# A graph layer on one core: two row statistics go from VectorE to ScalarE, and most due slots change

## The chip, the cores and the metric

The kernel runs on one core of a Trainium2 chip. The metric is the device time of one execution in microseconds; the kernel before takes 8865.19 us, the median of 3 runs (8860.37 to 8870.42).

## The reference

The input x is 50000 rows of 256 values (the channels), with 12500 edges. Each row is normalised, passed through a ReLU, and goes through one graph layer whose result is added to x:

```python
h = jnp.maximum(_layernorm(x, axis=-1), 0.0)
x = x + _L0_gnn_ref(h, edge_index, ...)
# in the layer, with x now h:
h_local = elu((agg + x) + gat_b)                 # agg: attention sums over the edges, 4 heads of 64
h_local = _layer_norm(h_local, ln_local_g, ln_local_b)
perm = argsort(deg + deg_noise)                  # rows in the order of their degree
y = _mamba(x[perm], ...)                         # in_proj, conv of 4 taps, silu, softplus,
                                                 # a recurrence with 16 states, gate, out_proj
h_attn = _layer_norm(x + y[inv], ln_global_g, ln_global_b)
gate = sigmoid(h_local @ wl.T + h_attn @ wg.T)
h = gate * h_local + (1.0 - gate) * h_attn
ff = relu(h @ ff1_w.T + ff1_b) @ ff2_w.T + ff2_b
return _layer_norm(h + ff, ln2_g, ln2_b)
```

So there are four row normalisations. The kernel calls them p (of the input), l (of the local branch, after the ELU), a (of the attention branch) and f (of the output).

## The kernel before

A first phase (some 1000 us) sorts the rows by degree and sums over the edges into a table in memory; the change doesn't touch it. The second phase, `periods`, is a software pipeline over 98 chunks of 512 rows. A period has 16 slots. In slot s the recurrence of a group of 16 channels with 16 states goes one step down the pipeline:

- ScalarE writes exp(dt * A) for the next slot into HS, which has two buffers (line 1234; two ACTIVATEs of 128x512, called a(s) for slot s). It waits for VectorE's product of two slots back.
- GpSimd multiplies DXR by BB into DB for two slots ahead (line 1089; called DB(s)). DB has three buffers, so it waits for the scan of three slots back.
- VectorE runs two scans (line 1553), a copy of the last states (1557) and the product with CC into GS (1563).
- TensorE sums four slots of GS into PSY (line 1402; y0 to y3), and SyncE loads DTR and DXR three slots ahead.

All else is side work: every step has a place in the tables `AT_DVE`, `AT_ACT`, `AT_POOL`, `AT_SP`, `AT_PE` and `USES`. A value v means slot v mod 16 of the period v // 16 after (or before, if negative) the chunk's own. An engine's `slot` function does the recurrence's part first and then, in the order of the code, whatever is due in that slot. Each queue is in order, and steps wait for each other by counting semaphores (`Placed`, `Steps`). TensorE's steps in `USES` share three PSUM banks, and `free_bank` waits until the last user of a bank has been read.

The steps that matter here, with the names used below:

- st_x (line 1538) and ag_x (1543): VectorE's bn_stats and bn_aggr, four each of 128x256 rows, for x = p, l, a, f.
- ln_x (`norm`, lines 1193 to 1205): ScalarE's Ln, Exp, a negation and four products of one column.
- ap_x: ScalarE's four ACTIVATEs of 128x256 that apply the normalisation (1261, 1273, 1287, 1248); their results are relu, nrL, nrA0 and nrA1, nr0 and nr1.
- exp and elu: ScalarE's Exp of the two halves of the local branch (1302), then VectorE's two scalar_tensor_tensor of 128x512 (1602).
- h0T, hLT, hAT: transposes by TensorE, each copied out by ScalarE. in0 to in3: in_proj; cv0 and cv1: convolution; dbc, dt0, dt1: the small projections; gate0 and gate1; ff1, ff2; out0 and out1: out_proj; hg0 and hg1: input of the ELU.
- tanh (1355) on ScalarE; gm and hh (1616, 1622) on VectorE: the gate. silu and tanh each have a table load before and one after.
- sp, sq on ScalarE (1211 to 1224) and pick on VectorE (1630, 1633): the softplus. yv0 and yv1 (1571): VectorE's product that reads PSY.
- gx: GpSimd's copy of four indices and four indirect DMAs that gather a chunk of x; ga: the same from the table; out: the scatter of the result; fg, fo, xb, diff, loc, dt, dtx: products and sums on GpSimd.

Of the kernel before, what the change touches and what calls it, by code (L numbers as in the profile page):

```python
# [24 lines left out]
P = 128  # L25
D = 256
# [7 lines left out]
SUB = CH // P  # L34
# [58 lines left out]
def build(nc, a, out):  # L93
# [10 lines left out]
    with ExitStack() as ctx:  # L104
        ctx.enter_context(nc.allow_non_contiguous_dma(reason="vectors by channel, a few hundred words each"))

        def sb(name, shape, dt=F32, c=ctx):
            return c.enter_context(nc.sbuf_tensor(name, shape, dt))
# [721 lines left out]
        NG = D // DPG  # L830
# [7 lines left out]
        def group(s):  # L838
# [59 lines left out]

        AT_DVE = dict(st_p=-20, pick0=-6, pick1=-4, yv0=10, yv1=16, rden=3, elu=16, st_l=16, st_a=17, gm=25, st_f=29,
                      hh=25)
        AT_ACT = dict(ln_p=-17, ap_p=-16, h0T0=-14, h0T1=-14, xcp0=-12, xcp1=-12, z0=-11, z1=-11, silu=-9, rd=-8,
                      sp0=-7, sq0=-7, sp1=-5, sq1=-4, exp=15, ln_l=16, ap_l=17, hLT0=18, hLT1=18, ln_a=17, ap_a=17,
                      hAT0=19, hAT1=19, tanh=24, f0=25, f1=26, f2=26, f3=27, ln_f=29, ap_f=30)
        AT_POOL = dict(gx=-24, dt0=-6, dt1=1, ga=-1, loc=6, diff=24, xb=22, fg=31, fo=31, out=35, dtx0=-6, dtx1=1)
        AT_SP = dict(rd=-7, bc=-3, st0=-3, st1=4)
        AT_PE = dict(y0=4, y1=9, y2=13, y3=16, D0=2, D1=12)
        USES = dict(h0T0=(-14, 1), h0T1=(-14, 0), in0=(-13, 1), in1=(-12, 0), in2=(-11, 2), in3=(-11, 1), cv0=(-11,
                    0), cv1=(-11, 1), dbc=(-9, 1), dt0=(-7, 2), dt1=(-6, 0), hg0=(13, 0), hg1=(14, 2), hLT0=(18, 2),  # L910
                    hLT1=(18, 1), out0=(16, 1), out1=(16, 2), hAT0=(18, 0), hAT1=(18, 2), gate0=(21, 2), gate1=(21,
                    0), ff1_0=(25, 1), ff1_1=(25, 0), ff1_2=(25, 1), ff1_3=(26, 2), ff2_0=(27, 1), ff2_1=(27, 2))
# [15 lines left out]
        ])  # L928
        a_dve = Placed(sem, "a_dve", [
            (AT_DVE["yv0"], "yv0"), (AT_DVE["yv1"], "yv1"), (AT_DVE["rden"], "den rden"), (AT_DVE["st_f"], "st_f ag_f"),  # L930
            (AT_DVE["st_p"], "st_p ag_p"), (AT_DVE["st_a"], "st_a ag_a"), (AT_DVE["elu"], "elu0 elu1"),
            (AT_DVE["st_l"], "st_l ag_l"), (AT_DVE["pick0"], "series0 pick0"), (AT_DVE["gm"], "gm0 gm1"),
            (AT_DVE["hh"], "h0 h1"), (AT_DVE["pick1"], "series1 pick1"),
        ])
        a_pool = Placed(sem, "a_pool", [
# [6 lines left out]
        def per_slot(*names):  # L942
# [117 lines left out]
        def _(pool):  # L1060
# [18 lines left out]
            def slot(c, m, s, on, was):  # L1079
# [38 lines left out]
                if due(at, s, on):  # L1118
                    cc = c - at // NG
                    if not first(cc):  # L1120
                        pool.wait_ge(s_out, cc * (16 * SUB))
                    alone(pool)
                    a_pool.done(nc.gpsimd.tensor_copy(idx_o[:, :].rearrange("p (s o) -> p s o", o=1),
                                                      perm[:, :, bass.ds(cc, 1)]), "idx_o")
                    a_pool.wait(pool, cc, "fo")
                    a_pool.wait(pool, cc, "idx_o")
# [60 lines left out]
        def _(act):  # L1187
# [38 lines left out]
            def slot(c, m, s, on, was):  # L1226
# [163 lines left out]
        def _(pe):  # L1390
# [22 lines left out]
            def free_bank(u, c, on, was):  # L1413

                bank = USES[uses[u]][1]
                for earlier, had, cc in ((uses[:u], on, c), (uses[u:], was, c - 1)):
                    for what in reversed(earlier):
                        k = USES[what][0] // NG
                        if USES[what][1] == bank and -k in had:
                            steps, name = freed[what]  # L1420
                            steps.wait(pe, cc - k, name)
                            return

            def slot(c, m, s, on, was):
                for p in range(NG // TILES):
# [7 lines left out]
                for u, what in enumerate(uses):  # L1433
# [6 lines left out]
                    free_bank(u, c, on, was)  # L1440
# [89 lines left out]
        def _(dve):  # L1530
# [15 lines left out]
            def slot(c, m, s, on, was):  # L1546
# [118 lines left out]
```

## Time and profile before

| | |
|---|---|
| median of the runs | 8865.19 us |
| the profiled execution | 8860.56 us, span 8858.5 us |
| first phase and filling | about the first 1100 us of the span |
| VectorE | 8091.9 us busy, 91% of the span |
| GpSimd | 6877.0 us, 78% |
| TensorE matmul | 7171.4 us, 81% |
| ScalarE | 6119.3 us, 69% |
| granted TensorE clock, mean | 0.896 |

The first eighth of the span is the first phase, in which few engines work. What matters is the steady part: from 1100 us on each period is like the one before it.

### The profile page before, as it was taken

To read this page: it belongs to the slowest core of one execution; us is meant where nothing else is said; L and a number is where in the kernel's file an instruction comes from. 1 tells how busy PE (TensorE), PEld (TensorE's weight loads), DVE (VectorE), ACT (ScalarE), POOL (GpSimd) and SP (SyncE) were. 2 spreads that over 40 slices of the span, in tenths; PEclk is the share of its full clock that TensorE was granted. 3 is DMA by queue.
4 is the path that set the end of the run, shared out by engine and by line. 5 is a ranking of instruction groups with operands and counts; after the bars stand their busy time and mean duration, and the time that the engine had idled before them with its cause. 6 is when DMAs were issued, how large, how long until landed. Compare 5 with 4: busy or idle time off the path is not lost.

```text
span 8858.5 us, 124845 instructions
## 1 busy us (share of the span) xinstructions
PE 7171.4 (81%) x26004; PEld 3706.3 (42%) x26004; DVE 8091.9 (91%) x13369; ACT 6119.3 (69%) x11880; POOL 6877.0 (78%) x4252
## 2 busy tenths in 40 slices
PE   7933388888888888888888888888888888888886
PEld 4721144444444444444444444444444444444443
DVE  8889499999999999999999999999999999999996
ACT  3510277777777777777777777777777777777775
POOL 4623488888888888888888888888888888888885
PEclk8755589999999999999999999999999999999998
DMA  7222355555555555555555555555555555555553
GB/s 296 72 22 26 68 153 162 154 157 152 151 161 154 155 155 147 162 152 158 152 149 162 154 156 153 150 160 154 156 155 147 162 153 156 154 149 161 154 155 89
DMA packets 674945, 1292.22 MB, mean 146 GB/s; under 512 B 97886, under 2 KB 112243, under 8 KB 674064
## 3 DMA queue, kind: packets, MB, share of 16 engines
q1 hardware_dynamic: 584296, 1086.78, 42.7%
q0 software_dynamic: 79968, 193.14, 8.9%
q8 instruction: 256, 4.19, 0.2%
q14 instruction: 625, 5.12, 0.2%
q10 hardware_dynamic: 9800, 2.99, 0.2%
HBM read 1057.38 MB, written 225.79 MB: 145 GB/s over the span
## 4 chain that ended last, share of the span: by engine, by line
PE 41%; DVE 20%; issue 14%; ACT 10%; POOL 1%; DMA 1%; DVEq 1%; ACTq 0%; SPq 0%; POOLq 0%
DVE HS L1553 11%; PE PSW L1507 8%; PE PSW L1513 8%; PE PSY L1402 4%; PE PSW L1471 4%; PE PSW L1474 4%; PE PSW L1480 4%; PE PSW L1465 4%; PE PSW L1501 2%; PE PSW L1524 2%; PE PSW L1519 2%; DVE st_f L1538 2%; DVE st_a L1538 2%; DVE LV L1602 1%; DVE st_l L1538 1%
## 5 line engine op out<-in xcount | busy, mean ns | idle before, releaser
L1089 POOL TENSOR_TENSOR DB<-DXR,BB 128x1024 f32<-128x1024 f32 x1568 | 3670.6, 2362 | 765.5 <-DVE HS L1553 378.8
L1553 DVE TENSOR_TENSOR_SCAN HS<-HS,last_h,DB 128x512 f32<-128x512 f32 x3136 | 3857.8, 1276 | 188.5 <-ACT HS L1234 109.9
L1234 ACT ACTIVATE HS<-DTR,a_rep 128x512 f32<-128x512 f32 x3136 | 2035.5, 685 | 167.3 <-DVE GS L1563 125.4
L1563 DVE TENSOR_TENSOR GS<-HS,CC 128x1024 f32<-128x1024 f32 x1568 | 1909.0, 1217 | 0.9
L1480 PE MATMUL PSW<-HAT,ff_w 128*128 128x512 f32 x1568 | 755.0, 615 | 102.1 <-ACT F L1378 93.0
L1402 PE MATMUL PSY<-GS,sel_y 128*32 128x512 f32 x6272 | 778.0, 605 | 43.9 <-issue 26.7
L1501 PE MATMUL PSW<-ident,H 128*128 128x128 f32 x784 | 192.3, 427 | 671.8 <-ACT RS L1287 601.6
L1507 PE MATMUL PSW<-H0T,in_w 128*128 128x512 f32 x1568 | 720.6, 602 | 6.2 <-ACT H0T L1296 5.4
L1495 PE MATMUL PSW<-ff_w,F 128*128 128x256 f32 x3136 | 709.3, 379 | 0.0
L1513 PE MATMUL PSW<-XCP,conv_d 128*128 128x512 f32 x1568 | 689.3, 592 | 0.0
L1495 PEld LDWEIGHTS PSW<-ff_w,F 128*128 128x128 f32 x3136 | 580.9, 190 | 70.8
L1129 POOL DMA_INDIRECT out_x<-OUT,idx_o x392 | 393.4, 1004 | 197.3 <-issue 150.8
L1076 POOL DMA_INDIRECT X<-in_x,idx x392 | 403.2, 1029 | 180.5 <-POOL idx L1169 90.7
L1480 PEld LDWEIGHTS PSW<-HAT,ff_w 128*128 128x128 f32 x1568 | 275.7, 190 | 569.0 <-issue 396.5
L1076 POOL DMA_INDIRECT AG<-agg_table,idx x392 | 398.2, 1016 | 103.9 <-issue 65.8
L1501 PEld LDWEIGHTS PSW<-ident,H 128*128 128x128 f32 x784 | 153.6, 224 | 752.7 <-issue 690.7
L1513 PEld LDWEIGHTS PSW<-XCP,conv_d 128*128 128x128 f32 x1568 | 296.9, 189 | 376.4 <-issue 376.1
L1507 PEld LDWEIGHTS PSW<-H0T,in_w 128*128 128x128 f32 x1568 | 290.6, 196 | 373.0 <-issue 365.5
L424 POOL DMA_INDIRECT agg_table<-esum,eidx x98 | 163.8, 1671 | 359.5 <-ACT esum L522 196.9
L1402 PEld LDWEIGHTS PSY<-GS,sel_y 128*32 128x32 f32 x6272 | 166.3, 110 | 652.4 <-issue 445.6
L1196 ACT ACTIVATE rs_f<-mv_f,eps_c 128x4 f32<-128x4 f32 x98 | 29.2, 298 | 592.4 <-DVE mv_f L1543 592.4
L1449 PE MATMUL PSW<-out_w,YV 128*128 128x256 f32 x1568 | 380.6, 385 | 42.6 <-DVE YV L1571 42.6
(219 smaller groups left out, 14445.3 us busy)
## 6 DMA issues: line engine op xcount, KB each, us to landing
DTR<-dt_rows SPq DMA_DIRECT2D x1568, 256.0 KB, 3.5
DXR<-dx_rows SPq DMA_DIRECT2D x1568, 256.0 KB, 3.9
agg_table<-zeros SPq DMA_DIRECT2D x98, 520.0 KB, 8.6
dt_rows<-DT SPq DMA_DIRECT2D x196, 256.0 KB, 2.0
dx_rows<-DTX SPq DMA_DIRECT2D x196, 256.0 KB, 2.3
BB<-bc_rows SPq DMA_DIRECT2D x196, 256.0 KB, 3.8
CC<-bc_rows SPq DMA_DIRECT2D x196, 256.0 KB, 4.8
X<-in_x,idx POOLq DMA_INDIRECT x392
```

The source lines that it names most:

```text
L1076: return nc.gpsimd.indirect_dma_start(dst, None, table, bass.IndirectOffsetOnAxis(idx[:, r, s:s + 1], 0), bounds_check=N - 1, oob_is_err=F ...
L1089: c_pool.done(nc.gpsimd.tensor_tensor(DB[:, db_at(m1, s1), :, :], DXR[:, s1 % LDR, :].unsqueeze(1).broadcast_to([P, QN, CH]), BB[:, m1 % 2 ...
L1234: c_act.done(nc.scalar.activation(HS[:, s1 % 2, q, :], DTR[:, s1 % LDR, :], ACT.Exp, scale=a_rep[:, q, group(s1):group(s1) + 1]), f"a{q}_{ ...
L1402: last = nc.tensor.matmul(PSY[32 * t:32 * t + 32, :], sel_y[:, e, :], GS[:, gs_at(m, s), q, :], start=False, stop=(e == 1 and q == QN - 1))
L1480: last = nc.tensor.matmul(w[:, :], ff1_w[:, k, h * P:(h + 1) * P], HAT[:, k, :], start=(k == 0), stop=(k == HALVES - 1))
L1495: last = nc.tensor.matmul(w[:, t % 2 * D:t % 2 * D + D], F1[:, k, t * P:(t + 1) * P], ff2_w[:, k, :], start=False, stop=(t % 2 == 1 and k ...
L1501: last = nc.tensor.transpose(w[:, t * P:(t + 1) * P], H0[:, mm % 3, t, h * P:(h + 1) * P], ident[:, :])
L1507: last = nc.tensor.matmul(w[:, :], in_w[:, k, h * P:(h + 1) * P], H0T[:, k, :], start=(k == 0), stop=(k == HALVES - 1))
L1513: last = nc.tensor.matmul(w[:, :], conv_d[:, h, k, :], XCP[:, h, k:k + CH], start=(k == 0), stop=(k == TAPS - 1))
L1538: last = nc.vector.bn_stats(st[x][:, t, :], rows_of(t))
L1553: c_dve.done(nc.vector.tensor_tensor_scan(hs[:, q, :], hs[:, q, :], DB[:, db_at(m, s), q, :], last_h[:, group(s), q:q + 1], ALU.mult, ALU. ...
L1563: c_dve.done(nc.vector.tensor_tensor(GS[:, gs_at(m, s), :, :], hs, CC[:, m % 2, :, :], ALU.mult), f"g{s}")
```

## The change

The statistics of p go from VectorE (bn_stats, bn_aggr) to ScalarE: four Copy ACTIVATEs that give the sums of the rows, the mean, four Square ACTIVATEs with the negated mean as bias that give the sums of squares, then Ln, Exp and four one-column products. The statistics of l go there too, but their row sums come from the ELU on VectorE, which becomes four instructions of 128x256 with an accumulator output. The tables of slots change nearly throughout. Two `alone` calls on GpSimd and a conditional one on TensorE (a semaphore increment each) are added ahead of steps. Cut to its core:

```diff
-        AT_DVE = dict(st_p=-20, pick0=-6, pick1=-4, yv0=10, yv1=16, rden=3, elu=16, st_l=16, st_a=17, gm=25, st_f=29,
-                      hh=25)
-        AT_ACT = dict(ln_p=-17, ap_p=-16, h0T0=-14, h0T1=-14, xcp0=-12, xcp1=-12, z0=-11, z1=-11, silu=-9, rd=-8,
-                      sp0=-7, sq0=-7, sp1=-5, sq1=-4, exp=15, ln_l=16, ap_l=17, hLT0=18, hLT1=18, ln_a=17, ap_a=17,
-                      hAT0=19, hAT1=19, tanh=24, f0=25, f1=26, f2=26, f3=27, ln_f=29, ap_f=30)
-        AT_POOL = dict(gx=-24, dt0=-6, dt1=1, ga=-1, loc=6, diff=24, xb=22, fg=31, fo=31, out=35, dtx0=-6, dtx1=1)
-        AT_SP = dict(rd=-7, bc=-3, st0=-3, st1=4)
-        AT_PE = dict(y0=4, y1=9, y2=13, y3=16, D0=2, D1=12)
-        USES = dict(h0T0=(-14, 1), h0T1=(-14, 0), in0=(-13, 1), in1=(-12, 0), in2=(-11, 2), in3=(-11, 1), cv0=(-11,
-                    0), cv1=(-11, 1), dbc=(-9, 1), dt0=(-7, 2), dt1=(-6, 0), hg0=(13, 0), hg1=(14, 2), hLT0=(18, 2),
-                    hLT1=(18, 1), out0=(16, 1), out1=(16, 2), hAT0=(18, 0), hAT1=(18, 2), gate0=(21, 2), gate1=(21,
-                    0), ff1_0=(25, 1), ff1_1=(25, 0), ff1_2=(25, 1), ff1_3=(26, 2), ff2_0=(27, 1), ff2_1=(27, 2))
+        AT_DVE = dict(st_p=23, pick0=-6, pick1=-4, yv0=12, yv1=16, rden=6, elu=16, st_l=16, st_a=17, gm=25, st_f=29,
+                      hh=25)
+        AT_ACT = dict(ln_p=-19, ap_p=-17, h0T0=-14, h0T1=-14, xcp0=-12, xcp1=-12, z0=-11, z1=-9, silu=-9, rd=-8,
+                      sp0=-7, sq0=-7, sp1=-4, sq1=-4, exp=15, ln_l=17, ap_l=17, hLT0=19, hLT1=19, ln_a=18, ap_a=18,
+                      hAT0=20, hAT1=22, tanh=25, f0=25, f1=27, f2=27, f3=27, ln_f=30, ap_f=30, sq_p=-19)
+        AT_POOL = dict(gx=-30, dt0=-6, dt1=-3, ga=-9, loc=7, diff=22, xb=18, fg=32, fo=34, out=43, dtx0=-6, dtx1=1)
+        AT_SP = dict(rd=-6, bc=-4, st0=-4, st1=4)
+        AT_PE = dict(y0=5, y1=9, y2=14, y3=16, D0=1, D1=13)
+        USES = dict(h0T0=(-15, 2), h0T1=(-15, 1), in0=(-14, 1), in1=(-14, 0), in2=(-11, 1), in3=(-10, 0), cv0=(-10,
+                    1), cv1=(-10, 2), dbc=(-9, 2), dt0=(-8, 2), dt1=(-5, 0), hg0=(14, 0), hg1=(14, 2), hLT0=(17, 0),
+                    hLT1=(17, 2), out0=(16, 1), out1=(16, 0), hAT0=(19, 2), hAT1=(21, 2), gate0=(22, 0), gate1=(23,
+                    1), ff1_0=(25, 1), ff1_1=(25, 0), ff1_2=(26, 1), ff1_3=(26, 2), ff2_0=(28, 2), ff2_1=(28, 1))
...
@@ ScalarE, ln_p
-                    norm(cc, "p")
+                    act.wait_ge(s_x, (cc + 1) * (16 * SUB))
+                    a_pe.wait(act, cc - 3, "out1")
+                    for t in range(SUB):
+                        last = nc.scalar.activation(H0[:, mm % 3, t, :], X[:, mm % 3, t, :], ACT.Copy,
+                                                    accum_out=sum_p[:, t:t + 1])
...
+                    a_act.done(nc.scalar.activation(nmean_p[:, :], sum_p[:, :], ACT.Copy, scale=-1.0 / D), "mean_p")
+                at = AT_ACT["sq_p"]
...
+                    for t in range(SUB):
+                        last = nc.scalar.activation(H0[:, mm % 3, t, :], X[:, mm % 3, t, :], ACT.Square,
+                                                    bias=nmean_p[:, t:t + 1], accum_out=sum_p[:, t:t + 1])
... (Ln, Exp and the four products of nm_p follow)
@@ ScalarE, ln_l
-                    norm(cc, "l")
+                    a_dve.wait(act, cc, "elu1")
+                    a_act.done(nc.scalar.activation(nmean_l[:, :], sum_l[:, :], ACT.Copy, scale=-1.0 / D), "mean_l")
+                    a_act.wait(act, cc, "mean_l")
+                    for t in range(SUB):
+                        last = nc.scalar.activation(squares[:, t, :], LV[:, t, :], ACT.Square, bias=nmean_l[:, t:t + 1],
+                                                    accum_out=ssq_l[:, t:t + 1])
... (Ln, Exp and the four products of nm_l follow)
@@ VectorE
-                at = AT_DVE["st_p"]
...
-                    stats(cc, "p", lambda t: X[:, mm % 3, t, :])
...
-                        a_dve.done(nc.vector.scalar_tensor_tensor(rows_b, rows_b, 1.0, home[f"hg{b}"][:, :],
-                                                                  ALU.min, ALU.max), f"elu{b}")
-                at = AT_DVE["st_l"]
...
-                    stats(cc, "l", lambda t: LV[:, t, :])
+                        for t in (2 * b, 2 * b + 1):
+                            last = nc.vector.scalar_tensor_tensor(LV[:, t, :], LV[:, t, :], 1.0,
+                                                                  home[f"hg{b}"][:, t % 2 * D:t % 2 * D + D], ALU.min,
+                                                                  ALU.max, accum_out=sum_l[:, t:t + 1])
+                        a_dve.done(last, f"elu{b}")
@@ GpSimd, gx
-                    a_dve.wait(pool, cc - 1, "st_p")
+                    a_act.wait(pool, cc - 1, "ssq_p")
```

## Rows read from the trace of the kernel before

**Rows 1.** The page: busy us (share); its costliest VectorE group (idle before it last).
```profile
PE 7171.4 (81%) x26004; PEld 3706.3 (42%) x26004; DVE 8091.9 (91%) x13369; ACT 6119.3 (69%) x11880; POOL 6877.0 (78%) x4252
...
L1553 DVE TENSOR_TENSOR_SCAN HS<-HS,last_h,DB 128x512 f32<-128x512 f32 x3136 | 3857.8, 1276 | 188.5 <-ACT HS L1234 109.9
```

**Rows 2.** Stretch by stretch: window, us, busy per engine, clock, DMA share, GB/s.
```profile
4000.00:5000.00 1000.00, 856.57 (x3092) 428.58 (x3094) 939.90 (x1387) 756.20 (x1448) 832.34 (x491) 0.94 0.55 155
```

**Rows 3.** VectorE in order of time: start us, us, line, out<-in, count, [idle before].
```profile
4015.09 1.29 DVE L1616 SCALAR_TENSOR_TENSOR PSW<-PSW,RS 128x512 f32<-128x512 f32 x2
...
4023.22 0.70 DVE L1630 SCALAR_TENSOR_TENSOR PSW<-SP_R,PSW 128x512 f32<-128x512 f32 x1 [1.09 <-ACT SP_R L1224]
...
4032.09 1.40 DVE L1538 BATCH_NORM_STATS2 st_p<-X 128x6 f32<-128x256 f32 x4
...
4034.29 0.70 DVE L1630 SCALAR_TENSOR_TENSOR PSW<-SP_R,PSW 128x512 f32<-128x512 f32 x1 [0.28 <-ACT SP_R L1224]
...
4052.54 0.68 DVE L1571 TENSOR_TENSOR YV<-PSY,XS 128x512 f32<-128x512 f32 x1
4053.14 1.27 DVE L1602 SCALAR_TENSOR_TENSOR LV<-LV,PSW 128x512 f32<-128x512 f32 x2
4054.45 1.40 DVE L1538 BATCH_NORM_STATS2 st_l<-LV 128x6 f32<-128x256 f32 x4
...
4056.38 2.47 DVE L1553 TENSOR_TENSOR_SCAN HS<-HS,last_h,DB 128x512 f32<-128x512 f32 x2
...
4060.09 1.42 DVE L1538 BATCH_NORM_STATS2 st_a<-PSW 128x6 f32<-128x256 f32 x4
...
4093.59 1.29 DVE L1616 SCALAR_TENSOR_TENSOR PSW<-PSW,RS 128x512 f32<-128x512 f32 x2
...
4096.20 2.47 DVE L1553 TENSOR_TENSOR_SCAN HS<-HS,last_h,DB 128x512 f32<-128x512 f32 x2
```

**Rows 4.** ScalarE in order of time, the same stretch.
```profile
4019.32 0.69 ACT L1211 ACTIVATE SP_Q<-PSW,cols 128x512 f32<-128x512 f32 x1 [1.13 <-PE PSW L1524]
...
4022.49 0.69 ACT L1224 ACTIVATE SP_R<-PSW,vertex_c 128x512 f32<-128x512 f32 x1
...
4059.20 2.06 ACT L1273 ACTIVATE LV<-LV,nm_l,rs_l 128x256 f32<-128x256 f32 x4
4062.07 0.30 ACT L1196 ACTIVATE rs_a<-mv_a,eps_c 128x4 f32<-128x4 f32 x1 [0.80 <-DVE mv_a L1543]
...
4063.84 1.93 ACT L1287 ACTIVATE RS<-PSW,nm_a,rs_a 128x256 f32<-128x256 f32 x4
4065.65 1.31 ACT L1234 ACTIVATE HS<-DTR,a_rep 128x512 f32<-128x512 f32 x2
4066.88 1.08 ACT L1296 COPY H0T<-PSW 128x512 f32<-128x512 f32 x2
```

**Rows 5.** TensorE in order of time, the same stretch.
```profile
4000.55 7.03 PE L1513 MATMUL PSW<-XCP,conv_d 128*128 128x512 f32 x16
4007.42 1.88 PE L1471 MATMUL PSW<-HLT,wl_w 128*128 128x512 f32 x4
...
4014.38 1.92 PE L1519 MATMUL PSW<-XS,xp_w 128*48 128x512 f32 x4
...
4065.00 1.97 PE L1501 MATMUL PSW<-ident,H 128*128 128x128 f32 x8 [6.29 <-ACT RS L1287]
```

**Rows 6.** Groups on ScalarE by form: count, busy us, mean ns, idle before.
```profile
L1273 ACT ACTIVATE LV<-LV,nm_l,rs_l 128x256 f32<-128x256 f32 x392 | 202.1, 586 | 0.0
L522 ACT COPY esum<-ps_M 128x260 f32<-128x260 f32 x98 | 36.9, 376 | 381.4 <-PE ps_M L613 319.9 <-DMA agg_table<-esum,eidx 61.5
```

**Rows 7.** Group on VectorE: the read of an accumulator, in the first phase.
```profile
L804 DVE DVE_READ_ACCUMULATOR2_ANT cnt<- 128x1 f32 x98 | 7.9, 81 | 0.0
```

**Rows 8.** GpSimd in order of time: the gather of x between its neighbours.
```profile
4013.80 0.18 POOL L1169 COPY idx<-perm 128x4 int32 x1
...
4019.95 2.37 POOL L1089 TENSOR_TENSOR DB<-DXR,BB 128x1024 f32<-128x1024 f32 x1
```

More of the change, by code:

```diff
@@ L875, in build @@
         HLT = sb("HLT", [P, HALVES, CH])
+        sum_p = sb("sum_p", [P, SUB])
+        sum_l = sb("sum_l", [P, SUB])
+        ssq_l = sb("ssq_l", [P, SUB])
+        nmean_l = sb("nmean_l", [P, SUB])
+        squares = sb("squares", [P, SUB, D], BF16)
+        nmean_p = sb("nmean_p", [P, SUB])
         rden = sb("rden", [P, SUB, NH])
@@ L930, in build @@
             (AT_DVE["yv0"], "yv0"), (AT_DVE["yv1"], "yv1"), (AT_DVE["rden"], "den rden"), (AT_DVE["st_f"], "st_f ag_f"),
-            (AT_DVE["st_p"], "st_p ag_p"), (AT_DVE["st_a"], "st_a ag_a"), (AT_DVE["elu"], "elu0 elu1"),
-            (AT_DVE["st_l"], "st_l ag_l"), (AT_DVE["pick0"], "series0 pick0"), (AT_DVE["gm"], "gm0 gm1"),
+            (AT_DVE["st_a"], "st_a ag_a"), (AT_DVE["elu"], "elu0 elu1"),
+            (AT_DVE["pick0"], "series0 pick0"), (AT_DVE["gm"], "gm0 gm1"),
             (AT_DVE["hh"], "h0 h1"), (AT_DVE["pick1"], "series1 pick1"),
@@ L948, in build @@
         c_pe = Steps(sem("c_pe"), "D0 y0 y1 D1 y2 y3")
+        READS = dict(h0T="relu", hg="relu", out="relu", cv="in1", dbc="silu1", dt="rd", hLT="nrL", hAT="nrA1",
+                     gate="hLT1")
+        READS["in"] = "h0T1"
         freed = dict(h0T0=(a_act, "h0T0"), h0T1=(a_act, "h0T1"), in0=(a_act, "in0"), in1=(a_act, "in1"),
@@ L1125, in slot @@
                     a_pool.wait(pool, cc, "fo")
+                    alone(pool)
                     a_pool.wait(pool, cc, "idx_o")
@@ L1143, in slot @@
                     a_act.wait(pool, cc, "hLT1")
+                    alone(pool)
                     a_act.wait(pool, cc, "hAT1")
@@ L1252, in slot @@
                 if due(at, s, on):
-                    cc = c - at // NG
-                    norm(cc, "p")
+                    cc, mm = c - at // NG, m - at // NG
+                    act.wait_ge(s_x, (cc + 1) * (16 * SUB))
[3 more added lines that the diff above has]
+                                                    accum_out=sum_p[:, t:t + 1])
+                    a_act.done(last, "sum_p")
+                    a_act.wait(act, cc, "sum_p")
+                    a_act.done(nc.scalar.activation(nmean_p[:, :], sum_p[:, :], ACT.Copy, scale=-1.0 / D), "mean_p")
+                at = AT_ACT["sq_p"]
+                if due(at, s, on):
+                    cc, mm = c - at // NG, m - at // NG
+                    a_act.wait(act, cc, "mean_p")
+                    for t in range(SUB):
+                        last = nc.scalar.activation(H0[:, mm % 3, t, :], X[:, mm % 3, t, :], ACT.Square,
+                                                    bias=nmean_p[:, t:t + 1], accum_out=sum_p[:, t:t + 1])
+                    a_act.done(last, "ssq_p")
+                    a_act.wait(act, cc, "ssq_p")
+                    a_act.done(nc.scalar.activation(rs["p"][:, :], sum_p[:, :], ACT.Ln, scale=1.0 / D, bias=eps_c[:, :]),
+                               "ln_p")
+                    a_act.wait(act, cc, "ln_p")
+                    a_act.done(nc.scalar.activation(rs["p"][:, :], rs["p"][:, :], ACT.Exp, scale=-0.5), "rs_p")
+                    a_act.wait(act, cc, "rs_p")
+                    for t in range(SUB):
+                        last = nc.scalar.activation(nm["p"][:, t:t + 1], nmean_p[:, t:t + 1], ACT.Identity,
+                                                    scale=rs["p"][:, t:t + 1])
+                    a_act.done(last, "nm_p")
                 at = AT_ACT["ap_p"]
@@ L1266, in slot @@
                     cc = c - at // NG
-                    norm(cc, "l")
+                    a_dve.wait(act, cc, "elu1")
+                    a_act.done(nc.scalar.activation(nmean_l[:, :], sum_l[:, :], ACT.Copy, scale=-1.0 / D), "mean_l")
+                    a_act.wait(act, cc, "mean_l")
+                    for t in range(SUB):
+                        last = nc.scalar.activation(squares[:, t, :], LV[:, t, :], ACT.Square, bias=nmean_l[:, t:t + 1],
+                                                    accum_out=ssq_l[:, t:t + 1])
+                    a_act.done(last, "ssq_l")
+                    a_act.wait(act, cc, "ssq_l")
+                    a_act.done(nc.scalar.activation(rs["l"][:, :], ssq_l[:, :], ACT.Ln, scale=1.0 / D, bias=eps_c[:, :]),
+                               "ln_l")
+                    a_act.wait(act, cc, "ln_l")
+                    a_act.done(nc.scalar.activation(rs["l"][:, :], rs["l"][:, :], ACT.Exp, scale=-0.5), "rs_l")
+                    a_act.wait(act, cc, "rs_l")
+                    for t in range(SUB):
+                        last = nc.scalar.activation(nm["l"][:, t:t + 1], nmean_l[:, t:t + 1], ACT.Identity,
+                                                    scale=rs["l"][:, t:t + 1])
+                    a_act.done(last, "nm_l")
                 at = AT_ACT["ap_l"]
@@ L1421, in free_bank @@
                             steps.wait(pe, cc - k, name)
-                            return
+                            return steps.part[name]
             def slot(c, m, s, on, was):
@@ L1439, in slot @@
                     h = int(what[-1]) if what[-1].isdigit() else 0
-                    free_bank(u, c, on, was)
+                    held = free_bank(u, c, on, was)
+                    reads = READS[what.rstrip("0123").rstrip("_")] if not what.startswith("ff") else "h1"
+                    if held and held in (a_act.part.get(reads), a_dve.part.get(reads)):
+                        alone(pe)
                     rows_h = slice(2 * h, 2 * h + 2)
```

12 lines of the change are left out of this document (2 added, 10 removed).

## The prediction, made before the result was known

> **What bounds the kernel now.** I read the page first. VectorE is busy 91% of the span, GpSimd 78%, ScalarE 69% [rows 1]. The stretch of the steady part says more: of 1000 us VectorE is busy 939.9, TensorE 856.6, GpSimd 832.3, ScalarE 756.2 [rows 2]. VectorE in order of time shows why it never reaches 100: the gate product starts at 4015.09 and again at 4093.59, so a period is 78.50 us, and in it VectorE only waits for ScalarE, 1.09 and 0.28 us at the two picks [rows 3] and 1.12 us at scans, 109.9 us over 98 periods [rows 1]. So VectorE sets the period, with four short waits. The reader is to see in those rows the price of each side step as the distance from its start to the next start: a bare slot is 4060.09 - 4056.38 = 3.71 us, st_l with its ag_l 4056.38 - 4054.45 = 1.93, st_p 4034.29 - 0.28 - 4032.09 = 1.92 [rows 3]. Last, TensorE in order of time: it sits idle 6.29 us until the attention branch's normalisation is out of ScalarE (RS), and then works without a gap through h0T, in_proj, convolution and gate [rows 5]. This second chain runs beside VectorE, and the question is whether it takes over.
>
> **The change on VectorE.** Of a period it loses st_p, 1.92, and st_l, 1.93. The ELU goes from two instructions of 512 columns, 1.31 us for both (4053.14 to 4054.45), to four of 256 with an accumulator output. Bounds: 1.31 if nothing is added; above, four 256-wide ones at bn_stats' 0.35 (1.40 for four [rows 3]) and four accumulator reads that cost twice their 81 ns [rows 7], 2.05. I take 1.60, the 1.40 and a little for each read, nearest to bn_stats. So VectorE has 3.85 - 0.29 = 3.56 us less to do in 78.50. If VectorE alone counted and its waits went too (2.49), the period would be 72.4.
>
> On the split of the ELU a rule speaks against the change. The Trainium skill ("VectorE: DVE Perf Modes", section on the TRN2 errata) says that each instruction pays a fixed cost, so that many small tiles pay it many times, and to tile at 512 elements or more; by its cycle formula for a PSUM source (an estimate from that page) the split costs 0.25 us a period, 25 us in all, where the row's spacing makes it 0.29 with the accumulator.
>
> **The change on ScalarE.** The trace has no ACTIVATE with an accumulator output, so its extra price R is unknown. Below: 0 (VectorE's read of 81 ns hides under its neighbour, or it is less [rows 7]). Above: that it makes the instruction run again, 0.586 [rows 6]. I take 0.15, near the smallest instructions. The plain prices: a 260-wide copy without column operands is 376 ns, a 256-wide with two of them 586 [rows 6], and four of the latter take 2.06 [rows 4], so their spacing is (2.06 - 0.59) / 3 = 0.49; without one column operand 0.40, without both 0.31. Added for p: four Copies 4 x (0.31 + R), the mean 0.24, four Squares 4 x (0.40 + R), less the negation 0.24: 2.84 + 8R. For l: 1.60 + 4R. Together 4.4 + 12R = 6.2 us. ScalarE's 59.4 us of a period (0.756 x 78.5) become 65.6: it still fits in a period as a sum, so it matters where these microseconds lie.
>
> The Trainium skill ("ScalarE: Activation LUTs", section Rules for kernel authors) says to keep adds and multiplies off ScalarE and on VectorE. As a price per step the rows bear it out: 1.92 us on VectorE for st_p against about 4.3 on ScalarE. Its consequence, that ScalarE becomes the bound, is the third rival below.
>
> **The period after, leg by leg.** Let t be the start of the second YV (4052.54), at slot 0; D10 is the scan of slot 10, which follows gate product and blend: 4096.20, that is t + 43.66 before.
>
> Leg 1, t to D10. The l chain on ScalarE is unbroken: the ELU ends at t + 2.2; mean 0.24; Squares 1.7 + 4R; Ln, Exp and the four products 1.53 (4063.84 - 4062.07 less the negation); nrL 2.0; then, in the order of the code, a(3) 1.22, the whole ln_a 1.77, nrA 1.81 (4063.84 to 4065.65) [rows 4]. That is t + 12.5 + 4R = t + 13.1. VectorE is done with st_a at about t + 7.8, so ScalarE no longer waits for it (0.80 before). TensorE can't begin earlier: by the new banks h0T1 lies in out0's bank (nrA0), hLT0 in out1's (nrA1), hLT1 in h0T0's. So hLT0, hLT1 end at t + 14.9 (0.9 each, 1.97 for two with latency [rows 5]) and in0 starts. From there TensorE's queue is, in order: in0 to in3 6.87 (sixteen matmuls like the convolution's), hAT 1.8, y0 1.9, convolution 6.87 (4000.55 to 4007.42), both gates 6.96 (4007.42 to 4014.38), dbc 1.9 [rows 5]: 26.3, so gate1 ends at t + 41.2. The tanh of the half takes 0.6, its gate product 0.6, the blend 1.4: D10 at t + 43.8. VectorE alone would be there at 43.66 - 1.93 + 0.29 - 1.12 = t + 40.9. So in this leg what VectorE gives up turns into a wait of about 3 us at the gate product, and removing st_l gains nothing: in the chain its 1.93 is replaced by 0.24 + 1.7 + 4R less the negation 0.24.
>
> GpSimd lies under this. Its slot 2 now holds fo, xb and the gather gx behind DB(4): two operations of the size of DB, 2.33 each, and 6.15 for the gather (4013.80 to 4019.95) [rows 8]. DB(4) can't start ahead of the scan of slot 1, t + 4.7, so DB(5) is ready at t + 4.7 + 4 x 2.33 + 6.15 = t + 20.2, while VectorE would want it at t + 2.2 + 1.93 + 4 x 3.71 = t + 19.0: a new wait of 1.2 us, hidden in the 3 us above. The earlier gather's data comes 11 slots ahead of its first reader; ga, moved from slot 15 to 7, and the scatter, moved from 3 to 11, have VectorE's gate and pick work over them; SyncE's wait for dbc's result moves one slot back (9 to 10) and so stands ahead of one load less, and its wait for dtx0 one slot forward (13 to 12), away from the loads that need that store. These I cost at nothing; if the cover goes it is a wait for DB, at most what the block of slot 2 costs.
>
> Leg 2, D10 to the next t. Before: 78.50 - 43.66 = 34.84. Of it: seven bare slots 25.97, a YV 0.60, two picks of 1.48 each, st_p 1.92, st_f 1.93, waits 1.09 and 0.28. After: st_p gone. The first pick finds its input (ScalarE finishes sq0 at t + 46.8, VectorE comes at t + 47.5). The second doesn't: sp1 moves into slot 12 beside sq1, so behind a(13), 1.22, there are 3.75 us (4019.32 to 4023.1 for the six [rows 4]), 4.97 from the start of slot 12, where VectorE arrives after 3.71 + 0.60: wait 0.7. Then the statistics of p, 4.4 + 8R = 5.6, lie in slot 13: ScalarE is through at about t + 64.5 and the scan of slot 15 wants a(15) only at t + 68.5. So leg 2 is 25.97 + 0.60 + 2.96 + 1.93 + 0.7 = 32.2.
>
> The period is 43.8 + 32.2 = 76.0, 2.5 less: nearly all of it is st_p and half of the pick's wait. Times 98 chunks 245 us; filling and draining I leave as they are (chunk 0 waits some 3 us longer for its first statistics, the last scatter is due 8 slots later in slots that have no scans; together under 10 us). The profiled execution took 8860.56, 2 us over its span and 5 under the median: 8860.6 - 245 = 8615, as a median about 8615.
>
> **The rivals.** (1) The chain through ScalarE and TensorE is shorter than I sum it (R near 0, steps that overlap), and leg 1 is VectorE's own with GpSimd's wait: 40.9 + 1.2 = 42.1, period 74.3, 8450; without that wait 8330. For it: all sums of latencies in a chain tend to be too long. Against: 6.29 us of idle TensorE end on RS already now [rows 5], and its queue has no gap after. (2) The chain is longer: each bank that comes free later than I put it delays in0, microsecond for microsecond, and with 2.5 us more the gain is gone: 8845 to 8880. For it: three banks for 27 uses, all assigned anew, and slots that were found for the move of p alone. Against: in my walk each bank but the three named is free over 1 us early. (3) ScalarE becomes the bound, slower than before: R acts four times in leg 1, and eight times in slot 13, where it shows once a(16) comes after VectorE's slot 0, from R = 0.46 on. 4 (R - 0.15) + 8 (R - 0.46) passes 2.5 us at R = 0.57, that is when an accumulator output costs another run of the ACTIVATE (0.586 [rows 6]); at R = 0.7 the period is 80.1 and the time 9010. Against it: VectorE's own accumulator read is 81 ns [rows 7].
>
> **How the numbers follow.** My forecast, 8615, with its own range of 8520 to 8720, has 0.60. Rival 1 has 0.18, gains that are smaller (8720 to 8840) 0.07, rival 2 and other ways to no change 0.05, rival 3 and other losses 0.10. A difference under 0.2%, 18 us, can't be told from no change. So faster 0.85, same 0.05, slower 0.10. The range that holds 8 in 10 leaves out half of rival 1 and all losses: 8430 to 8770.
>
> **What would show it.** In the trace of after: a period of 76.0; the gate product (line of gm) waits 2 to 3 us for ScalarE's tanh; a scan waits about 1 us for DB once a period; the second pick waits 0.7, the first nothing; st_p and st_l are gone and four ELU instructions take 1.6; ScalarE goes from the ELU to h0T without waiting for VectorE; TensorE's idle before in0 ends on ScalarE's copy or hLT. Wrong would be: VectorE busy over 97% (rival 1), or waits of scans for HS over 2 us a period (rival 3).

## The result: no gain, 0.3% slower

The changed kernel takes 8897.25 us (median of 6 runs, 8887.78 to 8914.28), the kernel before 8867.81 in the same comparison (6 runs). The ratio is 1.0034, with a 95% interval of 1.0021 to 1.0047: slower by 29 us, where I had forecast 8615. The forecast direction was wrong and the time lies outside the range.

The page of the changed kernel, as [rows 1] for the one before:

```profile
PE 7158.1 (80%) x26004; PEld 3630.2 (41%) x26004; DVE 8086.8 (91%) x12389; ACT 6691.7 (75%) x14232; POOL 6876.9 (77%) x4252
...
L1607 DVE TENSOR_TENSOR_SCAN HS<-HS,last_h,DB 128x512 f32<-128x512 f32 x3136 | 3856.2, 1275 | 239.7 <-POOL DB L1098 174.4
```

VectorE has 980 instructions less and is as busy as before: 8086.8 us against 8091.9. Two statistics worth 1.9 us a period each are gone, so something else on VectorE got longer by as much. The stretch of [rows 2] shows the same: 937 us of 1000 against 940.

```profile
4000.00:5000.00 1000.00, 847.39 (x3056) 414.96 (x3055) 937.07 (x1254) 825.51 (x1740) 830.16 (x491) 0.94 0.54 153
```

The instructions that write rden, the reciprocal of the softmax's denominators, say what it is. First a line of the kernel before, then the same one of the changed kernel (minimum, median and maximum ns):

```profile
L1578 DVE TENSOR_SCALAR rden<-AG x98: 161/228/2174, 1076.6 to 8732.1; 128x16 f32<-128x16 f32 x98
```
```profile
L1632 DVE TENSOR_SCALAR rden<-AG x98: 1040/3919/4147, 1100.8 to 8783.2; 128x16 f32<-128x16 f32 x98
```

One addition of a constant to 16 columns went from 0.23 to 3.92 us, with the same operands. In order of time, VectorE and then GpSimd in the changed kernel, about slots 5 and 6:

```profile
4018.36 2.47 DVE L1607 TENSOR_TENSOR_SCAN HS<-HS,last_h,DB 128x512 f32<-128x512 f32 x2 [2.02 <-POOL DB L1098]
...
4025.80 3.94 DVE L1632 TENSOR_SCALAR rden<-AG 128x16 f32<-128x16 f32 x1
4029.78 0.25 DVE L1634 RECIPROCAL rden<-rden 128x16 f32<-128x16 f32 x1
4030.05 2.47 DVE L1607 TENSOR_TENSOR_SCAN HS<-HS,last_h,DB 128x512 f32<-128x512 f32 x2
...
4041.16 1.29 DVE L1662 SCALAR_TENSOR_TENSOR PSW<-PSW,RS 128x512 f32<-128x512 f32 x2
4042.36 1.28 DVE L1668 SCALAR_TENSOR_TENSOR HAT<-PSW,HAT 128x512 f32<-128x512 f32 x2
4043.55 2.45 DVE L1607 TENSOR_TENSOR_SCAN HS<-HS,last_h,DB 128x512 f32<-128x512 f32 x2
...
4058.22 0.69 DVE L1676 SCALAR_TENSOR_TENSOR PSW<-SP_R,PSW 128x512 f32<-128x512 f32 x1 [1.39 <-ACT SP_R L1235]
...
4076.59 0.68 DVE L1625 TENSOR_TENSOR YV<-PSY,XS 128x512 f32<-128x512 f32 x1
4077.18 0.41 DVE L1651 SCALAR_TENSOR_TENSOR LV<-LV,PSW 128x256 f32<-128x256 f32 x1
4077.52 0.08 DVE L1651 DVE_READ_ACCUMULATOR LV<-LV,PSW 128x1 f32 x1
```
```profile
4015.77 9.32 POOL L1098 TENSOR_TENSOR DB<-DXR,BB 128x1024 f32<-128x1024 f32 x4
4025.06 2.34 POOL L1157 TENSOR_TENSOR RS<-HLT,HAT 128x1024 f32<-128x1024 f32 x1
4027.37 2.34 POOL L1098 TENSOR_TENSOR DB<-DXR,BB 128x1024 f32<-128x1024 f32 x1
4030.29 1.90 POOL L1108 TENSOR_TENSOR LV<-AG,rden 128x1024 f32<-128x1024 f32 x1 [0.58 <-DVE rden L1634]
```

GpSimd runs without a pause from 4015.77 to 4029.71, and the tensor_scalar ends at 4029.74, when GpSimd stops because its next operation needs rden. The boundary between two GpSimd operations at 4027.37 did not let it in. So it goes in 92 of the 98 periods. In five others the same boundary did let it in, without a pause of GpSimd, as here, where RS ends and DB follows at 3472.01; what decides between the two isn't known:

```profile
3470.43 1.65 DVE L1632 TENSOR_SCALAR rden<-AG 128x16 f32<-128x16 f32 x1
```
```profile
3472.01 2.34 POOL L1098 TENSOR_TENSOR DB<-DXR,BB 128x1024 f32<-128x1024 f32 x1
```

A page of the profile counts such an instruction as busy, not as waiting, so the list of waits says nothing of it.

This VectorE period is 79.04 us (4003.21 to 4082.25, the starts of st_a), against 78.50 before. Single periods differ a little: over the 97 periods between the first and the last rden of the lines above the mean is 79.20 us against 78.92, which over 98 periods makes 27 of the 29 us. From the YV (3997.55) to the scan of slot 10 it is 46.0 us where I had 43.8, from there to the next YV 33.0 where I had 32.2.

### The profile page after: what moved, and what is told of

It reads as the page before. It is cut to its first block, busy times and chain, and to the rows that moved or that the text cites. A ratio compares the mean times of both kernels' runs of the same rounds, so it can differ in the third digit from the quotient of the medians.

```text
span 8902.1 us, 126485 instructions
## 1 busy us (share of the span) xinstructions
PE 7158.1 (80%) x26004; PEld 3630.2 (41%) x26004; DVE 8086.8 (91%) x12389; ACT 6691.7 (75%) x14232; POOL 6876.9 (77%) x4252
## 4 chain that ended last, share of the span: by engine, by line
DVE 37%; issue 22%; PE 11%; POOL 9%; ACT 7%; DVEq 2%; POOLq 0%; DMA 0%; ACTq 0%; SPq 0%
DVE HS L1607 24%; PE PSW L1534 7%; DVE rden L1632 4%; POOL DB L1098 3%; DVE GS L1617 2%; DVEq L64 2%; POOL OUT L1125 2%; POOL XB L1147 2%; ACT HS L1245 2%; POOL X L1085 2%; DVE st_f L1592 2%; DVE LV L1651 1%; PE PSW L1561 1%; DVE PSW L1676 1%; DVE HAT L1668 1%
## 5 line engine op out<-in xcount | busy, mean ns | idle before, releaser
L1453 PE MATMUL PSY<-GS,sel_y 128*32 128x512 f32 x6272 | 797.5, 614 | 235.2 <-DVE GS L1617 212.0
L1534 PE MATMUL PSW<-HAT,ff_w 128*128 128x512 f32 x1568 | 808.3, 675 | 213.1 <-DVE HAT L1668 213.1
L1561 PE MATMUL PSW<-H0T,in_w 128*128 128x512 f32 x1568 | 805.5, 650 | 9.0 <-ACT H0T L1347 8.2
L1534 PEld LDWEIGHTS PSW<-HAT,ff_w 128*128 128x128 f32 x1568 | 329.2, 217 | 699.8 <-issue 371.0
L1555 PE MATMUL PSW<-ident,H 128*128 128x128 f32 x784 | 167.9, 354 | 554.0 <-ACT RS L1338 485.2
L1164 POOL TENSOR_TENSOR DT<-DT,SP_Q 128x512 f32<-128x512 f32 x196 | 249.0, 1270 | 409.5 <-DVE DT L1679 409.5
L1561 PEld LDWEIGHTS PSW<-H0T,in_w 128*128 128x128 f32 x1568 | 315.0, 218 | 371.0 <-issue 355.4
L1503 PEld LDWEIGHTS PSW<-out_w,YV 128*128 128x128 f32 x1568 | 302.6, 198 | 274.3 <-DVE YV L1625 191.2
```

What stands on the lines that cost most here:

```text
L1453: last = nc.tensor.matmul(PSY[32 * t:32 * t + 32, :], sel_y[:, e, :], GS[:, gs_at(m, s), q, :], start=False, stop=(e == 1 and q == QN - 1))
L1503: last = nc.tensor.matmul(w[:, t % 2 * D:t % 2 * D + D], YV[:, k, t * P:(t + 1) * P], out_w[:, k, :], start=False, stop=(t % 2 == 1 and k ...
L1534: last = nc.tensor.matmul(w[:, :], ff1_w[:, k, h * P:(h + 1) * P], HAT[:, k, :], start=(k == 0), stop=(k == HALVES - 1))
L1561: last = nc.tensor.matmul(w[:, :], in_w[:, k, h * P:(h + 1) * P], H0T[:, k, :], start=(k == 0), stop=(k == HALVES - 1))
```

## Experiments

Ten kernels were run in three groups, each group on one chip with the kernel before beside it (8868, 8865 and 8869 us).

**rden back in slot 3.**

```diff
-        AT_DVE = dict(..., yv1=16, rden=6, ...)
+        AT_DVE = dict(..., yv1=16, rden=3, ...)
```

> The changed kernel with one slot changed: rden (VectorE's tensor_scalar and reciprocal on the denominators) back in slot 3, where it was before, instead of slot 6. In the changed kernel's trace that tensor_scalar takes 3919 ns at the median against 228 ns before, and it ends when GpSimd's unbroken run of products ends. Theory A: the instruction is held as long as GpSimd runs tensor operations back to back, and this is what ate the gain. Then here it takes under 0.5 us, VectorE's leg from the second YV to the scan of slot 10 is 46.0 - 3.7 = 42.3 us, TensorE's gate chain (gate1 ended at 41.1 us after the YV, as I had forecast) takes over at 43.7, and with the second leg of 33.0 the period is 76.7 us instead of 79.0: about 8670 us, 2.2% under before. Theory B: the long instruction only fills a wait that would be there anyway (for data, or for GpSimd's product); then the time moves into waits and the kernel stays at 8880 to 8910.

Measured: 8668.45 us (5 runs), ratio to before 0.9776 (0.9762 to 0.9789); 229 us, 2.3 us a period, less than the changed kernel. VectorE in order of time:

```profile
4005.16 0.17 DVE L1632 TENSOR_SCALAR rden<-AG 128x16 f32<-128x16 f32 x1
...
4010.95 2.47 DVE L1607 TENSOR_TENSOR_SCAN HS<-HS,last_h,DB 128x512 f32<-128x512 f32 x2 [1.53 <-POOL DB L1098]
...
4031.42 1.30 DVE L1662 SCALAR_TENSOR_TENSOR PSW<-PSW,RS 128x512 f32<-128x512 f32 x2 [1.51 <-ACT PSW L1406]
...
4033.82 2.45 DVE L1607 TENSOR_TENSOR_SCAN HS<-HS,last_h,DB 128x512 f32<-128x512 f32 x2
...
4047.85 0.70 DVE L1676 SCALAR_TENSOR_TENSOR PSW<-SP_R,PSW 128x512 f32<-128x512 f32 x1 [0.77 <-ACT SP_R L1235]
```

The tensor_scalar takes 0.17 us, beside GpSimd's DMA issues of slot 2. The period (rden to rden) is 76.40 us, and both legs are as the prediction has them: 44.0 and 32.4 us against 43.8 and 32.2. Theory A stands, B falls. The held instruction had grown by 3.53 us a period (370.5 us in all against 24.4), but only 2.3 come back: the rest turns into waits, above all the gate product's for ScalarE's tanh.

**rden in slot 6, in another form.** Same values, same slot; the sum that it also forms is read by nobody.

```diff
-  nc.vector.tensor_scalar(rden[:, :, :], AG[:, :, D:AW], 1e-16, None, ALU.add)
+  nc.vector.tensor_scalar(rden[:, :, :], AG[:, :, D:AW], 1e-16, 0.0, ALU.add, ALU.add, accum_out=rden_s[:, :])
```

> The changed kernel with rden left in slot 6 beside GpSimd's run of products, but its tensor_scalar given an accumulator output that nobody reads (and a second constant of 0), so that the values are the same and the form of the instruction is another. Theory A1: what is held is this form of instruction, a copy-like one with one input in SBUF, which wants GpSimd's port; with the accumulator output it does without, takes about 0.3 us plus 0.08 for the read, and the time is that of rden in slot 3 within 30 us: about 8670. Theory A2: any VectorE instruction in this place is held: still 3.9 us and 8890. Theory C: it is the gathered table that it waits for: still 3.9 us.

Measured: 8667.82 us (4 runs), ratio 0.9774 (0.9759 to 0.9789). VectorE, then GpSimd at the same time:

```profile
4082.49 0.16 DVE L1633 TENSOR_SCALAR_CACHE_REDUCE rden<-AG 128x16 f32<-128x16 f32 x1
4082.58 0.08 DVE L1633 DVE_READ_ACCUMULATOR rden<-AG 128x1 f32 x1
4082.69 0.25 DVE L1636 RECIPROCAL rden<-rden 128x16 f32<-128x16 f32 x1
```
```profile
4081.76 2.34 POOL L1158 TENSOR_TENSOR RS<-HLT,HAT 128x1024 f32<-128x1024 f32 x1
```

In the middle of a GpSimd product the new form takes 0.16 us, and so does the reciprocal its 0.25. So it is neither the place nor the data (theories A2 and C fall) but the plain form of the tensor_scalar that is held. Not every VectorE instruction from SBUF to SBUF is: the copy of the last states stands behind every pair of scans of the changed kernel, often beside a GpSimd product, as at 4020.86, and never takes over 163 ns (minimum, median and maximum):

```profile
L1611 DVE COPY last_h<-HS x1568: 158/159/163, 1077.1 to 8825.7; 128x2 f32<-128x2 f32 x196
```

The Trainium skill ("SBUF — State Buffer", section Who interferes with whom) has this: VectorE's copies and tensor_scalars can, where their operands allow it, use a second pair of ports, which GpSimd also uses, and then one blocks the other fully, for the whole instruction; the form that also writes out its accumulator is named as an exception. On the two forms the trace agrees, with 0.16 against 3.92 us. On the length of the block the measurement goes further: in 92 of 98 periods it lasts over the boundary of two GpSimd operations.

**The local statistics back on VectorE**, once with rden in slot 6 and once in slot 3.

```diff
-  (mean_l, four Squares with accumulator, Ln, Exp, nm_l on ScalarE; four ELU instructions with accumulator)
+  norm(cc, "l") on ScalarE; two ELU instructions of 512 columns, then stats(cc, "l", ...) in slot 0
```

> The changed kernel with the local normalisation's statistics back on VectorE (two ELU instructions of 512 columns, bn_stats and bn_aggr in slot 0, Ln, Exp, negation and products on ScalarE as before); slots as in the changed kernel. VectorE has 1.93 us of statistics more and 0.06 less in the ELU. If VectorE with the held tensor_scalar bounds the period, the period becomes 79.04 + 1.87 = 80.9 us, about 9080 us, and the move of the local statistics is worth 180 us. If instead ScalarE's chain through the local statistics bounds it, the time stays at 8890 or falls by up to 0.2 us a period, 20 us.

> Both edits: local statistics back on VectorE and rden in slot 3, so of the change only the input's statistics and the new slots remain. Theory A with my chain: up to the gate product ScalarE and TensorE set the time and the local statistics cost the same on either engine (3.7 against 3.8 us); VectorE alone would be at the scan of slot 10 after 42.3 + 1.87 = 44.2 us against the chain's 43.7, so the period is about 77.2 us, 0.5 over that of rden in slot 3 alone: 8720 against 8670. Rival: VectorE bounds all of it and the local statistics are worth their full 1.87 us a period here too: 180 us between the two.

Measured: 9155.84 us (5 runs; 1.0324, 1.0310 to 1.0338) with rden in slot 6, and 8736.66 (4 runs; 0.9853, 0.9838 to 0.9868) with rden in slot 3. In the first, VectorE bounds the period, and the local move is worth 259 us, more than the 180 expected: VectorE's waits grew too. From 1100 to 8500 us the second pick waits 166.5 us for ScalarE, against 105.7 in the changed kernel, and the scans 186.7 us for DB, against 160.6. Why the pick's wait grew was not followed. In the second it is worth 68 us (8737 against 8668), as expected where ScalarE and TensorE set most of the leg. The input's move and the new slots alone, with rden free, are worth 8868 - 8737 = 131 us.

**The kernel before, rden in slot 1**, in the plain form and in the accumulator form (the edits shown above, in the kernel before, with rden=3 to rden=1).

> The kernel before with one slot changed: rden in slot 1 instead of slot 3. In the trace of before VectorE reaches that place at 4060.1 us, while GpSimd runs products without a gap from 4056.4 to 4062.2, pauses 0.18 us, and goes on to 4068.3. Theory A1 (a tensor_scalar in this form is held while GpSimd runs tensor operations): it takes 2 us if the 0.18 us pause lets it in, up to 8 us if not; the kernel loses at least 1.5 us a period, 150 us (9010 or more), though nothing else of the change is in it. Theory C (held only by something of the new slots): 0.2 us as before, and the time stays at 8865.

> The kernel before with rden in slot 1, as in the run that took 9054 us, but its tensor_scalar in the accumulator form. Theory A1 (the plain form is held by GpSimd's products, this one is not): 0.16 us instead of 2.17, and the time is that of the kernel before, 8865 to 8885. Rival: the slot itself costs the time, because the reciprocal there delays the statistics behind it: stays over 9000.

Measured: 9054.49 us plain (4 runs; 1.0210, 1.0194 to 1.0225) and 8895.08 in the other form (7 runs; 1.0029, 1.0018 to 1.0041). The plain one, VectorE and then GpSimd:

```profile
4061.23 2.12 DVE L1578 TENSOR_SCALAR rden<-AG 128x16 f32<-128x16 f32 x1
```
```profile
4057.45 4.65 POOL L1089 TENSOR_TENSOR DB<-DXR,BB 128x1024 f32<-128x1024 f32 x2
4062.06 1.25 POOL L1153 TENSOR_TENSOR DT<-DT,SP_Q 128x512 f32<-128x512 f32 x1
4063.49 1.26 POOL L1161 TENSOR_TENSOR DTX<-DT,XS 128x512 f32<-128x512 f32 x1 [0.18 <-POOL DT L1153]
```

It passes the boundary at 4062.06 held and gets in at 4063.3, in a pause of 0.18 us. In 14 of the 98 periods it stands beside DTX instead and takes 0.21 to 0.54 us: there it gets in as DTX ends, though DB follows at once. So the hold has nothing to do with the change: it costs the old kernel 159 us too (9054 against 8895). The slot by itself costs the other 26 us, which neither theory had; why, I didn't test.

**GpSimd's fo a slot earlier** (fo=34 to 33, with the accumulator form of rden).

> The changed kernel with rden's tensor_scalar in the accumulator form, and GpSimd's fo one slot earlier (33 instead of 34), so that the block between DB of slot 4 and DB of slot 5 is 2.3 us shorter and fo fills an idle 1.2 us ahead of it. The scan of slot 5 waited 1.5 us for DB. Theory: up to the gate product TensorE's chain sets the time, so VectorE only comes earlier to a wait that grows from 1.5 to about 2.7 us, and the kernel stays at 8668, at most 20 us less. Rival: the wait for DB costs its full 1.2 us a period, and the time falls to 8550.

Measured: 8660.19 us (5 runs; 0.9768, 0.9754 to 0.9781), 8 under the kernel with that form alone, though measured on another chip. VectorE's waits from 1100 to 8500 us (us in all, times, longest), first in the kernel with that form alone, then in this one:

```profile
DVE HS L1608 <- POOL DB L1099: 166.7, 80, 3.8
DVE PSW L1664 <- ACT PSW L1407: 119.2, 87, 1.8
DVE HS L1608 <- ACT HS L1246: 101.0, 78, 3.5
```

```profile
DVE HS L1608 <- ACT HS L1246: 165.3, 113, 3.6
DVE PSW L1664 <- ACT PSW L1407: 148.3, 96, 1.8
DVE PSW L1678 <- ACT SP_R L1236: 73.6, 96, 0.8
DVE HS L1608 <- POOL DB L1099: 65.1, 85, 2.5
```

The wait for DB fell from 166.7 to 65.1 us, and the waits for ScalarE took it: 165.3 for HS and 148.3 for the gate, from 101.0 and 119.2. So while other waits stand behind it, GpSimd's block costs the period next to nothing, as I had it in the prediction.

**dbc behind gate1**, alone, with fo=33, and with dt0 one slot later; all three with the accumulator form of rden, so that the kernel to compare with is the one of 8668 us.

```diff
-  dbc=(-9, 2), ... dt0=(-8, 2) ... AT_ACT rd=-8
+  dbc=(-8, 2), ... dt0=(-8, 2) ... AT_ACT rd=-7        # then, in the third: dt0=(-7, 2)
```

> The changed kernel with rden's tensor_scalar in the accumulator form, and TensorE's dbc behind gate1 instead of ahead of it (slot 8 instead of 7), its copy on ScalarE behind the tanh (slot 9 instead of 8). Theory: gate1 ends 1.85 us earlier and the gate product's wait of 1.5 us goes; ScalarE then waits about 1 us for dt0, and the first pick 0.7 us for ScalarE. Net 0.8 us a period, 80 us: about 8590. Rival: TensorE's chain doesn't bound this leg (the wait is filled by another), no change.

> Both of the last two edits. Theory: with gate1 earlier the wait for DB is no longer hidden, so now the earlier fo gains something, 0.3 to 0.8 us a period on top: 8510 to 8560. Rival: nothing on top of dbc behind gate1, since the first pick then waits for ScalarE.

> The kernel with dbc behind gate1, and with dt0 one slot later, so that TensorE sums y1 (1.9 us) while it would wait for ScalarE's copy of dbc. In the trace of dbc behind gate1 TensorE sat idle 1.21 us there; the sixteen small matmuls behind it took 3.27 us instead of 1.92, at a granted clock of 0.56, and the kernel came out at 8860 instead of the 8590 I expected. Theory D: the clock, which falls after that idle, is what cost the time; without the idle the matmuls of y1 take 1.9 us again and the clock of the steady part is back from 0.91 to 0.95. dt0 comes 0.5 us later, the first pick waits 1.6 us, and that eats what the gate gives: about 8670, within 40. Rival E: the clock is a side effect, and the time is lost by the later copy of dbc (ScalarE, SyncE and the pick behind it): 8840 to 8880 still.

Measured: 8860.04 us (11 runs; 0.9994, 0.9985 to 1.0003), 8842.64 (11 runs; 0.9978, 0.9969 to 0.9987) and 8706.67 (4 runs; 0.9819, 0.9803 to 0.9836). The first missed by 270 us. Its TensorE in order of time, one VectorE instruction, and then stretches of TensorE (window, us, busy, granted clock, DMA share, GB/s):

```profile
4020.10 1.92 PE L1574 MATMUL PSW<-XS,xp_w 128*48 128x512 f32 x4
4023.23 1.09 PE L1579 MATMUL PSW<-RD,dt_w 16*128 16x512 f32 x2 [1.21 <-ACT RD L1417]
4024.25 3.27 PE L1454 MATMUL PSY<-GS,sel_y 128*32 128x512 f32 x16
...
4055.23 3.53 PE L1454 MATMUL PSY<-GS,sel_y 128*32 128x512 f32 x16 [2.05 <-DVE GS L1618]
```
```profile
4027.56 1.22 DVE L1618 TENSOR_TENSOR GS<-HS,CC 128x1024 f32<-128x1024 f32 x1 [1.57 <-PE PSY L1454]
```
```profile
4006.00:4020.00 14.00, 14.00 (x34) 1.00 0.34 101
...
4024.30:4027.50 3.20, 3.20 (x18) 0.56 0.77 218
...
4055.20:4058.70 3.50, 3.47 (x17) 0.53 0.37 102
4058.70:4065.00 6.30, 6.30 (x27) 0.99 0.82 247
```

Gate1 did come earlier and the gate product's wait went. But TensorE now sat idle 1.21 us ahead of dt0, and the granted clock of y1 behind it was 0.56, near the lower of the two levels, 1.2 of 2.4 GHz: 3.27 us instead of 1.92. VectorE's product into GS has to wait until y1 has read the buffer, 1.57 us here and 124.6 us from 1100 to 8500 us; in the kernel of 8668 us all idle time ahead of these products is 1.4 us. In the kernel with dt0 later, y1 stands in place of that idle:

```profile
4030.17 1.92 PE L1454 MATMUL PSY<-GS,sel_y 128*32 128x512 f32 x16
...
4062.15 1.92 PE L1454 MATMUL PSY<-GS,sel_y 128*32 128x512 f32 x16 [2.05 <-DVE GS L1618]
```

It takes 1.92 again, the clock from 4000 to 5000 us is back from 0.92 to 0.95, and the kernel from 8860 to 8707. That is at the edge of what theory D gave (8630 to 8710) and far from rival E. But the edit does two things: it takes away the low clock, and it puts y1 ahead of the idle and of dt0 (2.2 us together). How much each gives back was not separated; at the full clock y1 would have ended 1.35 us earlier (an estimate from 3.27 and 1.92), and that is most of the 1.57. Both picks wait now (215.0 us against 73.6), so dbc behind gate1 is no gain in any of the three. In the second, fo=33 gained 17 us on top, where I gave it 30 to 80.

## Why the prediction was wrong

- **What failed is a step I never priced: rden, from slot 3 to slot 6.** The prediction goes through the moved steps of GpSimd and SyncE and costs them at nothing, and takes rden along inside leg 1 at its old 0.25 us. Beside GpSimd's run of products it takes 3.92, and the 229 us that this costs are more than the 200 us that all else of the change gains. With that one slot undone the kernel is at 8668, inside the range and 0.6% over the forecast of 8615. None of the signs that I had listed for being wrong shows it: VectorE is busy 94% of the steady stretch, not over 97, and the scans wait little for HS. The trace of before had the warning: the group's maximum was 2174 ns, in its first period, beside products of GpSimd, at a median of 228, which a mean of 249 hides.
- **GpSimd's block** I did see, and saw only a late DB in it. RS and the next DB, with which it catches up behind the gather, are also what holds the tensor_scalar. The wait for DB was 1.5 us with rden free (I had 1.2) and 2.0 in the changed kernel.
- **Leg 1 with rden free:** 44.0 us against 43.8. gate1's end in the changed kernel is 4038.8, 41.3 us after the YV, against 41.2:

```profile
4036.95 1.88 PE L1528 MATMUL PSW<-HAT,wg_w 128*128 128x512 f32 x4
```

  The gate product's wait was 1.5 us and not the 2 to 3 I listed as the sign; with the 1.5 for DB it makes up the 3 us between VectorE and the chain. That the leg comes out to 0.2 us is in part luck, in two places. In the changed kernel the four in_proj steps take 7.7 us and not 6.87, as the granted clock is 0.83 in their first 4.1 us; and hAT takes 1.0 and not 1.8, as I had priced transposes from a row of before in which the clock was 0.50. The two errors cancel. And the last link was another:

```profile
4030.80 1.07 ACT L1406 ACTIVATE PSW<-PSW 128x512 f32<-128x512 f32 x2
```

  In the kernel with rden in slot 3 the tanh of the first half, which the gate product waits for, starts at 4030.80, and gate1 ends at 4031.23. What the tanh stands behind is ScalarE's own queue: the copy of dbc, which waited 1.11 us for TensorE, the ACTIVATEs for HS and a table load.
- **Leg 2:** 32.4 against 32.2, the second pick's wait 0.77 against 0.7. In the changed kernel itself that wait is 1.39.
- **The accumulator output on ScalarE** costs 0.1 us, not 0.15: four Squares stand 0.49 apart where I had 0.40 + R, the Copies 0.40 where I had 0.31 + R:

```profile
4079.41 0.49 ACT L1306 ACTIVATE squares<-LV,nmean_l 128x256 bf16<-128x256 f32 x1
4079.80 0.19 ACT L1306 ACTIVATION_READ_ACCUMULATOR squares<-LV,nmean_l 128x1 f32 x1
4079.90 0.49 ACT L1306 ACTIVATE squares<-LV,nmean_l 128x256 bf16<-128x256 f32 x1
```

  The third rival, which needed 0.57, never came near. On VectorE the four ELU instructions take 1.37 us (4077.18 to 4078.55), not 1.60: the split costs 0.06 us a period, accumulators included, where I had taken 0.29. The 0.25 worked out from the Trainium skill ("VectorE: DVE Perf Modes", section on the TRN2 errata) was too high as well.
- **That removing st_l gains nothing in leg 1** was too strong: with rden free it is worth 68 us, 0.7 a period; I had given 0.5 in the expectation, none in the prediction.
- **The remaining 50 us** between 8668 and 8615 are 0.5 us a period: 0.4 in the two legs, and the rest in periods that I did not read. The single periods differ by 2.10 us (76.40 against 78.50), the means from the first to the last rden by 2.04 (76.88 against 78.92).

## What to carry to other kernels

When steps of a pipeline change slots, price every moved instruction again, also the small ones that stay on their engine, by what the other engines run at the new place. Here a short plain tensor_scalar between SBUF tiles could not stand beside an unbroken run of GpSimd operations; an accumulator output, or a slot in which GpSimd issues DMAs, freed it. A group's maximum against its median can show such a hold where busy shares and waits show nothing.

## What the runs showed of the hardware

- A plain tensor_scalar of 16 columns from SBUF to SBUF was held up to 4.1 us while GpSimd ran products (5.3 us once, in the kernel with rden in slot 3), in 92 of 98 periods over the boundary between two of them, and got in at a pause of 0.18 us. In five periods the boundary alone let it in. With an accumulator output it took 0.16 us in the middle of a product; a reciprocal there kept its 0.25, and a copy of 2 columns its 0.16.
- An idle stretch of 1.21 us on TensorE was followed by 3.2 us at a granted clock of 0.56, and y1 took 3.27 us instead of 1.92; the one of 2.05 us ahead of y2 by 3.5 us at 0.53. In the kernel with dt0 later the same 2.05 us ahead of y2 left its matmuls at 1.92, so an idle stretch alone doesn't decide it.
- An ACTIVATION_READ_ACCUMULATOR shows as 0.19 us and costs 0.1 between starts; VectorE's shows as 0.08 and costs nothing that can be seen at a spacing of 0.34 for 256 columns.
